# A graph transformer layer: qkv placed before the edge groups, seven one-hot buffers, the second tile in the flag code, q and k scaled on VectorE

## The edit

Of the edge stage, which ends at the instruction that counts `A_done`:

- x is normalised first, and its transposes and all ten projections come before the first group, in banks 4 to 7; 18 matmuls of zeros stand ahead of them. The banks of the counts are zeroed after the projections.
- There are seven one-hot buffers in place of four. Fourteen jobs are left (sums, 5 transposes of q and k, 4 and 4 products), and two groups stand after each of them; the first three groups stand before the sums.
- The flag code holds a group's second tile, so TensorE addresses it directly; the loop is entered for a third tile alone.
- q and k are multiplied by the inverse norms on VectorE, no longer on GpSimd. A column of ones beside each k block lets one matmul give both sums over k.
- The square root is called once at the start, on a column of ones. GpSimd makes its constants in another order, with a semaphore for each.

Of the diff, with the lines that change the order of the work:

```diff
...
-    OHB = 4
-    LEAD = 3
+    OHB = 7
...
-        FIRST = LEAD
-        TR = -(-KC * T // 4)
-        JOB_QK = TR
-        JOB_VZ = JOB_QK + T
-        JOB_M = JOB_VZ + T
+        QKV_BANKS = (7, 4, 5, 6)
+        JOB_M = 0
         JOB_QKT = JOB_M + 1
         JOB_U = JOB_QKT + T
         JOB_N = JOB_U + 4
         JOBS = JOB_N + 4
-        SUMS = P + 1
+        FIRST = 3
         halves = [(hg, hf) for hg in range(2) for hf in range(2)]
...
+        def groups_past(job):
+            return [g for g in (OHB + 2 * job - 1, OHB + 2 * job) if OHB <= g < NG]
+
+        def x_bank(j):
+            return ps[:, 4 + j, :]
...
-            pool.wait_ge(norms_ready, 1)
-            for t in range(T):
-                q4 = qk[:, t, :].rearrange("p (w h d) -> p w h d", w=2, d=D)
-                nc.gpsimd.tensor_tensor(q4, q4, nrm[:, :, t, :, None].broadcast_to([TP, 2, H, D]), ALU.mult
-                                        ).then_inc(qk_scaled, 1)
...
+            act.wait_ge(root_ready, 1)
+            nc.scalar.activation(root[:, :], root[:, :], ACT.Sqrt)
...
             def fill(g):
-                if g >= NG:
-                    return
                 if g >= OHB:
                     act.wait_ge(oh_free, g - OHB + 1)
-                for j in range(act_steps(g)):
-                    ins = nc.scalar.activation(oh[:, g % OHB, 0, j, :], ids_m1[:, :], ACT.Sign,
-                                               bias=half_src[:, g * GC + j:g * GC + j + 1])
-                ins.then_inc(steps_ready, 1)
+                step_rows(g, 0, act_steps(g)).then_inc(steps_ready, 1)
+
+            def fill_past(job):
+                for g in groups_past(job):
+                    fill(g)
 
             def square(t):
-                act.wait_ge(b7_free, JOB_QK + t + 1)
-                nc.scalar.activation(sq[:, t, :], qk[:, t, :], ACT.Square).then_inc(sq_ready, 1)
-
-            for g in range(LEAD):
-                fill(g)
+                act.wait_ge(qk_ready, t + 1)
+                nc.scalar.activation(sq[:, t, :].rearrange("p (b c) -> p b c", b=4), qk[:, t, :, 0:P], ACT.Square
+                                     ).then_inc(sq_ready, 1)
+
+            act.wait_ge(ids_ready, 1)
+            act.wait_ge(half_ready, 1)
+            step_rows(0, 0, 3)
             act.wait_ge(var_ready, 1)
             nc.scalar.activation(rstd[:, :], rstd[:, :], ACT.Sqrt).then_inc(std_ready, 1)
...
+            step_rows(0, 3, act_steps(0)).then_inc(steps_ready, 1)
+            for j in range(3):
+                own = slice(2 * TP * j, min(2 * TP * (j + 1), N))
+                act.wait_ge(xT_ps, j + 1)
+                nc.scalar.copy(xnT[:, :, own], x_bank(j)[:, 0:KC * (own.stop - own.start)].rearrange(
+                    "p (c n) -> p c n", c=KC)).then_inc(xT_copied, 1)
+            for t in range(T):
+                fill(1 + t)
                 square(t)
-
-            for t in range(T):
-                act.wait_ge(b7_full, JOB_VZ + t + 1)
-                nc.scalar.copy(vz[:, t, 0:2 * C], ps[0:TP, 7, :]).then_inc(b7_free, 1)
-                fill(FIRST + JOB_VZ + t + LEAD)
-                if t == 1:
+            for t in range(T):
+                act.wait_ge(qkv_ps, T + t + 1)
+                nc.scalar.copy(vz[:, t, 0:2 * C], ps[0:TP, QKV_BANKS[(T + t) % 4], :]).then_inc(vz_ready, 1)
+                if t == 0:
                     act.wait_ge(sums_ready, 1)
...
+                if t == 2:
+                    fill(T + 1)
+
+            fill_past(JOB_M)
             for j in range(T):
                 act.wait_ge(b7_full, JOB_QKT + j + 1)
                 nc.scalar.copy(qkT[:, 4 * TP * j:4 * TP * (j + 1)], ps[:, 7, 0:4 * TP]).then_inc(b7_free, 1)
-                fill(FIRST + JOB_QKT + j + LEAD)
+                fill_past(JOB_QKT + j)
...
-            dve.wait_ge(pool_const, 1)
+            dve.wait_ge(in_x, 16)
+            for t in range(T):
+                ins = nc.vector.bn_stats(bn[:, t, :], x_sb[:, t, :])
+            step(ins)
+            for t in range(T):
+                ins = nc.vector.bn_aggr(mv[:, t, :], bn[:, t, :])
+            step(ins)
+            nc.vector.tensor_scalar(rstd[:, :], mv[:, :, 1], LN_EPS, None, ALU.add).then_inc(var_ready, 1)
+            dve.wait_ge(ids_ready, 1)
             step(nc.vector.tensor_tensor(ge, dst_f[:, None, :].broadcast_to([TP, T + 1, NCH]),
                                          thr[:, :, None].broadcast_to([TP, T + 1, NCH]), ALU.is_ge))
+            dve.wait_ge(std_ready, 1)
+            step(nc.vector.reciprocal(rstd[:, :], rstd[:, :]))
+            for t in range(T):
+                nc.vector.tensor_scalar(xn[:, t, :], x_sb[:, t, :], mv[:, t, 0:1], rstd[:, t:t + 1],
+                                        ALU.subtract, ALU.mult).then_inc(xn_ready, 1)
             step(nc.vector.tensor_tensor(inr, ge[:, 0:T, :], ge[:, 1:T + 1, :], ALU.subtract))
             nc.vector.tensor_reduce(in_tile[:, :, :], inr.rearrange("p k (g j) -> p k g j", j=GC),
                                     AX.X, ALU.add).then_inc(flag_rows, 1)
...
+            def fill_past(job):
+                for g in groups_past(job):
+                    fill(g)
+
+            def biased(t):
+                dve.wait_ge(qkv_ps, t + 1)
+                nc.vector.tensor_tensor(qk[:, t, :, 0:P], ps[0:TP, QKV_BANKS[t % 4], :].rearrange("p (b c) -> p b c", b=4),
+                                        bqk_sb[:, :].rearrange("p (b c) -> p b c", b=4), ALU.add).then_inc(qk_ready, 1)
...
+            fill(0)
...
+            biased(0)
+            fill(1)
+            biased(1)
+            head_sums(0)
+            biased(2)
+
...
+            step(nc.vector.tensor_reduce(flag_2[:, :], by_group, AX.X, ALU.max))
+            step(nc.vector.tensor_tensor(flag_f[:, :, :], flag_w[:, :, :],
+                                         flag_2[:, None, :].broadcast_to([1, T, NG]), ALU.not_equal))
+            step(nc.vector.tensor_tensor(flag_w[:, :, :], flag_w[:, :, :], flag_f[:, :, :], ALU.mult))
+            nc.vector.tensor_copy(more[:, :, :], flag_w[:, :, :])
+            step(nc.vector.tensor_reduce(flag_3[:, :], by_group, AX.X, ALU.max))
+            step(nc.vector.scalar_tensor_tensor(flag_g[:, :], flag_2[:, :], 8.0, flag_m[:, :], ALU.mult, ALU.subtract))
+            step(nc.vector.scalar_tensor_tensor(flag_g[:, :], flag_3[:, :], 128.0, flag_g[:, :], ALU.mult, ALU.add))
+            nc.vector.tensor_scalar(flags[:, :], flag_g[:, :], float(E), None, ALU.add).then_inc(flags_ready, 1)
+
+            head_sums(1)
+            biased(3)
+            biased(4)
+            head_sums(2)
+            head_sums(3)
+            head_sums(4).then_inc(sums_ready, 1)
+            fill(2)
+            dve.wait_ge(std_ready, 2)
...
+            dve.wait_ge(norms_ready, 1)
+            for t in range(T):
+                q4 = qk[:, t, :, 0:P].rearrange("p b (h d) -> p b h d", d=D)
+                scale = nrm[:, t].rearrange("p w (b h) -> p (w b) h", h=HG)[:, :, :, None]
+                nc.vector.tensor_tensor(q4, q4, scale.broadcast_to([TP, 4, HG, D]), ALU.mult
+                                        ).then_inc(qk_scaled, 1)
+            for g in range(3, OHB):
+                fill(g)
 
             dve.wait_ge(b7_full, JOB_M + 1)
...
-            fill(FIRST + JOB_M + LEAD)
+            fill_past(JOB_M)
             for j in range(T):
-                fill(FIRST + JOB_QKT + j + LEAD)
...
+            def zeroed(b):
                 mm(ps[:, b, :], zeros[:, 0:P], zeros[:, :], start=True, stop=False, skip_group_check=True)
+
+            pe.wait_ge(zeros_ready, 1)
+            for n in range(18):
+                zeroed(1 + n % 3)
+            pe.wait_ge(ident_ready, 1)
+            for j in range(3):
+                first, last = 2 * j, min(2 * j + 2, T)
+                pe.wait_ge(xn_ready, last)
+                for c in range(KC):
+                    for t in range(first, last):
+                        at = TP * (c * (last - first) + t - first)
+                        ins = nc.tensor.transpose(x_bank(j)[:, at:at + TP], xn[:, t, P * c:P * (c + 1)],
+                                                  ident[0:TP, 0:TP])
+                ins.then_inc(xT_ps, 1)
+
+            def projected(n, t, parts):
+                for lo, hi, w in parts:
+                    for c in range(KC):
+                        ins = mm(ps[0:TP, QKV_BANKS[n % 4], lo:hi], xnT[:, c, TP * t:TP * (t + 1)], w[:, c, :],
+                                 start=(c == 0), stop=(c == KC - 1))
+                ins.then_inc(qkv_ps, 1)
+
+            pe.wait_ge(in_wqkv, 16)
+            for t in range(T):
+                pe.wait_ge(xT_copied, min(t // 2 + 1, 3))
+                if 1 <= t < 4:
+                    pe.wait_ge(xT_copied, t)
+                if t == 4:
+                    pe.wait_ge(qk_ready, 1)
+                projected(t, t, [(0, 2 * C, wqkv_sb[:, :, 0:2 * C])])
+                if t == 1:
+                    pe.wait_ge(flag_rows, 1)
```

(153 more changed lines are left out.)

163 lines of the change are left out of this document (51 added, 112 removed).

## What the kernel has to compute

```python
def _layernorm(x, axis=-1, eps=1e-05):
    m = jnp.mean(x, axis=axis, keepdims=True)
    v = jnp.var(x, axis=axis, keepdims=True)
    return (x - m) / jnp.sqrt(v + eps)

# x (625, 256), src and dst (20000,) sorted by dst; 8 heads of 32; HID 1024, 8 experts
def gnn(x):                                  # mean over in-edges, then two linear maps
    sums = jax.ops.segment_sum(x[src], dst, num_segments=625)
    counts = jax.ops.segment_sum(jnp.ones_like(dst, dtype=x.dtype), dst, num_segments=625)
    aggr = sums / jnp.maximum(counts, 1.0)[:, None]
    return aggr @ W_l.T + x @ W_r.T + b_r

def mix(x):                                  # q, k, v: (8, 625, 32), from x @ Wqkv.T + bqkv
    v1 = jnp.concatenate([jnp.ones((B, H, N, 1), dtype=v.dtype), v], axis=-1)
    qn = _normalize(q) * (scale * temperature)
    kn = _normalize(k) * scale
    vN = v1 / N
    kv_mod = jnp.einsum('bhni,bhnj,bhne->bhije', kn, kn, vN)
    kv = jnp.einsum('bhnd,bhne->bhde', kn, vN)
    vsum = jnp.sum(vN, axis=-2)[:, :, None, :]
    y = 0.5 * einsum('bhni,bhnj,bhije->bhne', qn, qn, kv_mod) + scale ** 2 * einsum('bhnd,bhde->bhne', qn, kv) + scale ** 4 * vsum
    return (y[..., 1:] / y[..., :1] -> (N, C)) @ Wproj.T + bproj

def ffn(x):                                  # each node by its most likely expert alone
    Hd = gelu(x @ W1 + b1)
    probs = softmax(Hd @ Wg + bg)
    e = argmax(probs)
    return probs[e] * (Hd @ Wd[e] + bd[e])

xn = _layernorm(x)
x = x + gnn(xn) + mix(xn)
x = x + ffn(_layernorm(x))
```

## Baseline

| | |
|---|---|
| time, median of 3 runs | 314.94 us (314.72 to 317.7) |
| profiled execution: its time, and its span | 314.94 us, 312.9 us |
| granted TensorE clock, mean of the span | 0.92 |
| TensorE matmul busy | 254.1 us (81%) |
| ScalarE busy | 155.7 us (50%) |
| VectorE busy | 145.2 us (46%) |
| GpSimd busy | 27.5 us (9%) |
| HBM over the span | 46 GB/s |
| chain that ended last: TensorE, ScalarE, VectorE, "issue" | 69%, 11%, 9%, 7% |

### Profiler output for the unedited kernel

How to read it: one execution, slowest core, us unless ns; L and a number is a source line. 1 busy time by engine, 2 the same in 40 slices (tenths; PEclk the granted TensorE clock), 3 DMA queues, 4 the chain that set the end, 5 groups by cost and what they waited for, 6 DMA issues and landing times.

```text
span 312.9 us, 4852 instructions
## 1 busy us (share of the span) xinstructions
PE 254.1 (81%) x1460; PEld 158.1 (51%) x1461; DVE 145.2 (46%) x398; ACT 155.7 (50%) x225; POOL 27.5 (9%) x47
## 2 busy tenths in 40 slices
PE   0559779969995948858887899699739998999991
PEld 0226334647863524422222788455425556888881
DVE  3999629939282873367500646760180003111110
ACT  1998759739374983758888000243301435422200
POOL 7000000006000000050000000000025000000132
PEclk9967979999786996999999799889969999999998
DMA  4730000000000000003992000000002300000011
GB/s 126 288 101 2 3 0 2 2 0 3 2 0 0 2 2 0 2 2 114 425 418 120 2 1 0 2 0 0 0 8 79 85 0 0 2 1 0 16 33 33
DMA packets 6036, 14.70 MB, mean 47 GB/s; under 512 B 2855, under 2 KB 3922, under 8 KB 4862
## 3 DMA queue, kind: packets, MB, share of 16 engines
q1 hardware_dynamic: 4590, 12.42, 10.8%
q0 software_dynamic: 1280, 1.31, 1.6%
q10 hardware_dynamic: 144, 0.66, 0.5%
HBM read 13.07 MB, written 1.30 MB: 46 GB/s over the span
## 4 chain that ended last, share of the span: by engine, by line
PE 69%; ACT 11%; DVE 9%; issue 7%; DMA 1%; POOL 0%; DVEq 0%; ACTq 0%
PE ps L1076 13%; PE ps L1014 11%; PE ps L825 9%; PE ps L853 6%; PE ps L934 5%; ACT qk_sb L505 5%; ACT mem L443 4%; PE ps L988 3%; PE ps L1053 3%; PE ps L827 2%; PE ps L836 2%; PE ps L972 1%; DMA edges_sb<-in_edges 1%; PE ps L982 1%; PE ps L984 1%
## 5 line engine op out<-in xcount | busy, mean ns | idle before, releaser
L443 ACT ACTIVATE mem<-ids_m,half_src 125x628 bf16<-125x628 f16 x109 | 79.7, 809 | 4.1 <-PE ps L840 4.1
L565 DVE TENSOR_SCALAR mem<-node_ids,dst_f 125x628 bf16<-125x628 f16 x160 | 53.4, 399 | 20.2 <-PE ps L840 20.2
L825 PE MATMUL ps<-mem 125*128 125x501 bf16 x160 | 53.2, 413 | 7.1 <-DVE mem L569 3.5
L1076 PE MATMUL ps<-mem 128*125 x192 | 41.7, 380 | 0.2 <-DVE row L789 0.2
L1076 PEld LDWEIGHTS ps<-mem 128*125 128x125 f32 x192 | 35.9, 188 | 6.0 <-issue 0.6
L1014 PE MATMUL ps<-xnT,w_sb 128*128 128x512 f32 (+1 forms) x128 | 37.1, 448 | 1.4 <-ACT xnT L528 0.8
L827 PE MATMUL ps<-mem 125*128 125x126 bf16 x160 | 37.1, 232 | 0.0
L825 PEld LDWEIGHTS ps<-mem 125*128 x160 | 17.1, 107 | 30.2 <-issue 18.5
L505 ACT ACTIVATE qk_sb<-ps,sc_col 125x626 f32<-125x626 f32 (+1 forms) x40 | 29.1, 779 | 5.5 <-PE ps L934 5.5
L1014 PEld LDWEIGHTS ps<-xnT,w_sb 128*128 128x128 f32 x128 | 20.2, 195 | 18.3 <-issue 17.1
L519 ACT ACTIVATE mem<-ps,b_sb 128x625 f32<-128x625 f32 x16 | 12.5, 783 | 21.4 <-PE ps L1014 21.4
(11 more groups left out here) (185 smaller groups left out, 280.0 us busy)
## 6 DMA issues: line engine op xcount, KB each, us to landing
mem<-in_wd SPq DMA_DIRECT2D x8, 1024.0 KB, 11.7
w_sb<-in_w SPq DMA_DIRECT2D x1, 1024.0 KB, 8.8
wqkv_sb<-in_w_qkv SPq DMA_DIRECT2D x1, 768.0 KB, 4.3
x_all<-in_x ACTq DMA_DIRECT2D x1, 640.0 KB, 4.9
row<-rows_sorted SPq DMA_DIRECT2D x1, 579.7 KB
wlr_sb<-in_w_lr SPq DMA_DIRECT2D x1, 512.0 KB, 5.9
bqk_all<-in_b_qk SPq DMA_DIRECT2D x1, 256.0 KB, 5.1
wproj_sb<-in_w_proj SPq DMA_DIRECT2D x1, 256.0 KB, 6.6
```

Of the source, the lines that this page charges most:

```text
L443: ins = nc.scalar.activation(oh[:, g % OHB, 0, j, :], ids_m1[:, :], ACT.Sign, bias=half_src[:, g * GC + j:g * GC + j + 1])
L565: return nc.vector.tensor_scalar(oh[:, g % OHB, 1, j, :], node_ids[:, :], dst_f[:, g * GC + j:g * GC + j + 1], None, ALU.is_equal)
L825: mm(psf[:, bass.ds(first * BANK, TW + 1)], node_of, oh[:, buf, 0, j, 0:TW + 1], start=False, stop=False, skip_group_check=True)
L1076: ins = mm(ps[0:TP, b, 0:C], hT_step[:, b, k, :], wd_sb[:, bass.ds(e, 1), k, :], start=(k == 0), stop=(k == KH - 1))
```

## A guess before measuring

It took the edge stage, with ScalarE the dearer producer, to bound the kernel up to 135.40 us. 54 + 64 = 118 plus 1 to 2 us ends it near 120; 314.9 - 15.5 = 299.4, so 299 us, range 290 to 308.

## Timing with the edit

The edit saved 8.4% of the run time.

The changed kernel takes 296.63 us (median of 12 runs, 289.22 to 299.58); the kernel before, timed with it, 319.89 us (12 runs, 314.72 to 325.77). The ratio is 0.916, with a 95% interval of 0.910 to 0.923: faster by 8%. The ratio comes from the undisturbed runs alone, and so does the profiled execution, which took 290.7 us; the median over all runs is higher.

A forecast was written before the change was run, and what follows sets the result against it.

The forecast's parts named there:

- the loop's 15 us: Edge stage, TensorE at the second tile: the change removes most of 15.0 us of idle put down to issue.
- ScalarE's long run of rows: Edge stage after first q/k transposes at about 54 us: 80 rows, 58.5 us, and about 5 us of copies, to 118.
- the forecast gain of 15.5 us: Whole kernel: edge stage ends near 120 in place of 135.4 us, the rest untouched, so 314.9 - 15.5 = 299.4.
- the way to the other side: Lower clock in qkv, sums and groups: transposes at 68, stage end 138, kernel 318 us; slower by over 1%: 0.03.
- ScalarE paces the new stage: Edge stage: ScalarE, the dearer producer at about 2.5 us a group, has 58.5 us of rows after the q/k transposes.
- seven buffers let the producers run on past the second tile: Edge stage: with seven buffers the producers run on and the second tile no longer stops them; no separate size given.
- Taking 17.0 us and more of projections out from between the groups: Edge stage: qkv moved ahead removes 17.0 us and more between groups, but stands alone before the first group.

## Review

### Why the prediction was right in its direction and short in its size

**The main cause.** Up to the change, TensorE paced the edge stage almost to its end (only from 122.6 to 131.0 us is the chain of waits ScalarE's, which had waited 6.3 us for work behind the last gap), and four times it walked through a loop of four tiles to find one second tile. It stood still for 15.0 us in these loops, and the matmuls behind the longer gaps ran at 1.2 in place of 2.4 GHz. With the second tile in the flag code and nothing else changed, the stage ended at 114.2 us against 135.4 before and 113.1 with the whole change: 21.2 of 22.3 us. With everything else changed and only the loop kept, it ended at 131.0 us.

**Right: the loop's 15 us would go.** They did: no idle is left before the second tile's matmuls. But I gave the loop its idle time alone, and it was worth 17.9 to 21.2 us. A part of the rest is work at half clock right behind the gaps: the ten matmuls of a second tile took 2.77 us behind a gap of 3.3 us and take 1.41 us now, four matmuls of a projection took 3.44 us behind a gap of 3.7 us where the next four took 1.82, and the granted clock, 0.66 in two stretches of 10 us that hold such work, is 1.00 there now. Another part is a half-clock stretch at the sums over k, with no gap ahead of it, that lasted 7 us before and 3 us with the code alone. It comes and goes between executions of one kernel as well, so this part may not be the loop's. I had read the lower clock only as a danger to the new kernel, not as a cost of the old one.

**Mis-sized: when ScalarE's long run of rows starts.** The 15 us of the loop were no term of my sum, and that they lie near the forecast gain of 15.5 us is chance. The sum ran over the schedule after the change: first group at 36 us, sums done at 49, first q and k transposes at 54, then 64 us of ScalarE's work and 1 to 2 us for a last group, so an end near 120. The first three came at 35.1, 45.5 and 48.2 us. The two groups between the sums and the transposes took 2.7 us at full clock where I allowed 5, and the sums went in 4.5 us. From ScalarE's first q and k copy to the end it took 113.1 - 48.9 = 64.3 us. So the stage ended at 113.1 in place of 120, and the gain in it was 22.3 us where I forecast about 15.5, mostly because that start came 5 to 6 us sooner. In a second profiled execution of the same kernel the copy came at 50.3 us and the end 62.7 us behind it, at 113.0, so the split between the two terms is good to some 1.5 us only.

**Did not come: the way to the other side.** I had feared half clock in the projections and sums, the first q and k transposes at 68 us, half clock in the groups behind, and so a kernel of 318 us. The clock was 0.66 from 10 to 15 us, when the projections began, and 0.50 in the first group (35.1 to 37.7 us). The other projections ran at 0.97 to 1.00, the sums at 1.00, and so did every stretch from 45 to 115 us. In the second execution the groups right behind the sums fell to 0.50, and the first q and k copy came 1.5 us later, not 14.

**Right by the trace, but not the bound alone: ScalarE paces the new stage.** It was busy 10.0 of 10 us from 55 to 105 us. Yet with eleven of its rows moved to VectorE the stage ended only 1.6 us earlier, and from the first q and k copy to the end it took 64.0 us against 64.3, with 5.3 us less of ScalarE's work in it. Something stands right behind it: the chain of waits then goes to TensorE for some 40% and to VectorE for 37%, and which of them binds is open. Nor is this pace new with the whole change: with the code alone the chain of waits is ScalarE's from 77.9 to 109.9 us.

**Wrong: seven buffers let the producers run on past the second tile.** With seven buffers and the loop kept, the gaps came through almost one for one, 17.9 us for 16.6 us of gaps, since ScalarE waited for the transposes and products that stand behind them, 16.9 us from its first q and k copy on, against 0.9. And with seven buffers added to the code alone, in the old order, the stage ended at 121.1 us, later than the 114.2 us without them.

**Right in sign, small beside the code: the rest.** Taking 17.0 us and more of projections out from between the groups looked like a large saving and is not one: they are TensorE's work wherever they stand. On top of the code, everything else brought 1.1 to 1.5 us of the stage, and 3.3 us of the kernel by the lowest times of four runs each. With the loop kept, everything else brought 4.4 us (135.4 to 131.0), and with the code and seven buffers already there, the new order and the scaling brought 7.9 us (121.1 to 113.1). What the scaling on VectorE brings by itself was not tried.

**The absolute time was in part luck.** I named 299 us and the median is 296.63 us. The forecast gain was 5%, the measured one 8.4% (7.7 to 9.0). The two profiled executions, 314.94 us before and 290.7 us after, are 24.2 us apart where I forecast 15.5. The median lies 5.9 us above the second of them, and by one more profiled execution the extra time lies behind the edge stage: the edge stage ended at 113.0 us there too, and the rest took 182.9 in place of 175.8 us. That extra time, which I had not reckoned with, brought the median up to my number.

### What to carry to other kernels

When TensorE stands in "issue" for microseconds around a branch, the gap costs its own length and then the work behind it at the lower clock: price both, and make the common case one computed address instead of a search. Buffers bridge a gap only for an engine whose next instruction needs nothing from behind it; look at what else the producer waits for, in program order, before counting its lead. In a stage where two engines are both near full, the one that the chain of waits names can still have slack: move a few rows between them to see what binds, before building on it. And compare a forecast term by term: a total can come out near the truth with its terms off.

### What the runs showed of the hardware

An empty pass of the loop on TensorE, a load of one value and a branch, left about 1.25 us of idle: 15.0 us for 12 empty passes in the kernel before, and 16.6 us, 1.4 us each, in the changed kernel with the loop. That is an average, since a pass can also hide behind matmuls that still run. Behind a second tile, two passes left a gap of 2.27 us and three one of 3.66 us (2.26 and 3.73 in the other kernel), so one pass more cost 1.4 to 1.5 us. The Trainium skill ("Advanced Engine Details and Errata", Control Flow Timing) gives about 51 ns for a branch and 108 ns for a compare-and-branch; an estimate from these for one pass is some 0.2 us. The measured pass is six times that or more, so branches alone do not explain it. The Trainium skill also has a rule ("Runtime: NRT & Kernel Launch", Instruction fetch mechanics) that a taken branch out of the loaded pages has to wait for a DMA fetch. The trace does not bear it out here: from 113 to 119 us of the kernel before, which holds the gap of 4.84 us, it has no DMA packet at all, and none around the other long gaps either (37 to 42, 62 to 67, 93.5 to 97.5 us), though it does record fetches of instructions elsewhere (one of 0.02 MB between 83 and 85 us). What fills the pass stays open.

The clock also fell with no gap ahead. In the sums over k, 60 narrow matmuls in a row (40 in the changed kernel) with TensorE busy all the time, or in the group right behind them, it went to 0.50 in six of the eight profiled executions. It stayed there for 7 us in the kernel before, 3 us with the code alone, both times, and 10 us with the code and seven buffers. In two, the first of the changed kernel and the one with eleven rows moved, it stayed at 1.00. What decides it is not shown.

The part behind the edge stage, with no instruction changed, took 174.6 to 182.9 us in eight profiled executions. Where it took 175.8 us the granted clock was 0.94 from 170 to 230 us and 1.00 from 230 to 285 us; where it took 182.2 to 182.4 us it was 0.86 and 0.94. A gain of 1 or 2% in one stage of such a kernel is better read from where that stage ends than from the whole time.
